# FP4 chains of the last tiles in two PSUM banks, a reordered sync queue, and input loads issued by ScalarE

## The diff under test

SyncE's order is new over the whole kernel: in each step send_o, fetch_o and spread_K now stand first, and store and load_r last. From tile 8 on, the loads of ctx^T and x^T are issued by ScalarE at the end of its step, on its own queue. The ring of residual tiles has 8 places in place of 7. The FP4 chains of tiles LAST - 2 and LAST use bank b_K, those of LAST - 3 and LAST - 1 stay in b_Y; cq and blk have two copies. The orders of the first four tiles and of the last ones are new on all engines.

```diff
-    RING = 7
+    RING = 8
...
-        blk = sb("blk", [P, 8, NB])
-        cq = sb("cq", [P, D])
+        blk = sb("blk", [P, 2, 8, NB])
+        cq = sb("cq", [P, 2, D])
...
+        def bank_Y(t):
+            return b_K if t in (LAST - 2, LAST) else b_Y
+
+        def apart(t):
+            return t >= LAST - 2
...
+            load_half(1, 0, wraw[0], WqT)
+            load_r(0)
             load_half(0, 0, wraw[1], WkT)
-            load_half(1, 0, wraw[0], WqT)
             load_c(0)
+            load_half(1, 1, wraw[0], WqT)
+            load_half(2, 0, wraw[2], WvT)
+            load_half(0, 1, wraw[1], WkT)
+            load_c(1)
             load_x(0)
-            load_half(0, 1, wraw[1], WkT)
-            load_half(1, 1, wraw[0], WqT)
-            load_r(0)
-            load_half(2, 0, wraw[2], WvT)
-            load_c(1)
+            load_half(2, 1, wraw[2], WvT)
             load_qk_bias()
+            load_r(1)
             load_x(1)
...
             for i in range(2, LAST - 3):
-                send_v(i)
-                load_r(i + 2)
-                load_c(i + 3)
+                send_o(i - 1)
+                fetch_o(i - 1)
+                spread_K(i + 1)
+                send_v(i + 1)
+                spread_P(i)
+                fetch_v(i + 1)
                 if i >= 4:
                     store(i - 4)
-                fetch_o(i - 1)
-                fetch_v(i)
-                spread_K(i + 1)
-                spread_P(i)
-                load_x(i + 4)
-                send_o(i)
-            send_v(LAST - 3)
-            load_r(LAST - 1)
-            load_c(LAST)
-            store(LAST - 7)
-            fetch_o(LAST - 4)
-            fetch_v(LAST - 3)
+                load_r(i + 3)
+                if i < 4:
+                    load_c(i + 4)
+                    load_x(i + 4)
...
+            def next_x(t):
+                act.wait_ge(xT_lo, t - 1)
+                act.dma_start(xin[:, t % 2, :], x_T[t]).then_inc(x_in[t % 2], 16)
+
+            def next_c(t):
+                act.wait_ge(cT_lo, t - 1)
+                act.dma_start(cin[:, t % 2, :], ctx_T[t]).then_inc(c_in[t % 2], 16)
...
                 act.wait_ge(ln2_r, 8 * t + 8)
-                if valid(t - 1):
+                if t == 0:
+                    act.wait_ge(wlow_ok, 2)
+                elif apart(t):
+                    act.wait_ge(xdq_ok, t - 1)
+                    act.wait_ge(KA_ok, NT)
+                else:
                     act.wait_ge(xdq_ok, t)
-                else:
-                    act.wait_ge(wlow_ok, 2)
-                act.activation(b_Y[:, :], R[:, t % RING, :], ACT.Identity, bias=w[:, s, 11:12],
+                act.activation(bank_Y(t)[:, :], R[:, t % RING, :], ACT.Identity, bias=w[:, s, 11:12],
                                scale=w[:, s, 12:13]).then_inc(xh2_ok, 1)
 
             def steps_of_y(t):
                 act.wait_ge(y_ok, t + 1)
                 if valid(t - 1):
-                    act.wait_ge(r_ok, t)
-                act.activation(cq[:, :], b_Y[:, :], ACT.Abs, scale=A4).then_inc(cq_ok, 1)
+                    act.wait_ge(r_ok, t - 1 if apart(t) else t)
+                act.activation(cq[:, t % 2, :], bank_Y(t)[:, :], ACT.Abs, scale=A4).then_inc(cq_ok, 1)
 
             def clamp_low(t):
                 act.wait_ge(r_ok, t + 1)
-                act.activation(b_Y[:, :], b_Y[:, :], ACT.Relu, bias=F4_MAX).then_inc(low_ok, 1)
+                act.activation(bank_Y(t)[:, :], bank_Y(t)[:, :], ACT.Relu, bias=F4_MAX).then_inc(low_ok, 1)
...
                 clamp_low(i - 2)
                 keep_o(i)
                 clamp_high(i - 2)
+                next_c(i + 4)
+                next_x(i + 4)
...
                 dve.wait_ge(cl_ok, t + 1)
                 if valid(t - 1):
                     dve.wait_ge(dT_mm, t)
-                dve.scalar_tensor_tensor(out=blocks(xdq[:, :]), in0=blocks(b_Y[:, :]), scalar=F4_MAX,
-                                         in1=per_block(blk[:, 5, :]), op0=ALU.subtract, op1=ALU.mult,
+                dve.scalar_tensor_tensor(out=blocks(xdq[:, :]), in0=blocks(bank_Y(t)[:, :]), scalar=F4_MAX,
+                                         in1=per_block(blk[:, t % 2, 5, :]), op0=ALU.subtract, op1=ALU.mult,
                                          reverse0=True).then_inc(xdq_ok, 1)
 
...
+            first_mask()
             pe.wait_ge(set_dve, 1)
             warm(10, b_PV)
-            first_mask()
             mean_q(0)
             warm(6, b_PV)
             mean_q(1)
             warm(8, b_PV)
             project_K(0)
-            project_K(1)
             project_Q(0)
             project_V(0)
+            project_K(1)
             weight_max_all()
             scores(0)
+            project_Q(1)
             project_V(1)
             project_K(2)
-            project_Q(1)
+            scores(1)
             project_V(2)
             attend(0)
-            scores(1)
...
-            project_o(LAST - 3)
+            project_o(LAST - 5)
+            scores(LAST - 3)
+            attend(LAST - 4)
+            project_Q(LAST - 2)
+            project_K(LAST - 1)
+            feed_forward(LAST - 7)
+            project_V(LAST - 1)
+            project_Q(LAST - 1)
+            scores(LAST - 2)
+            attend(LAST - 3)
+            project_o(LAST - 4)
+            project_K(LAST)
+            transpose_xdq(LAST - 6)
+            project_V(LAST)
             attend(LAST - 2)
-            feed_forward(LAST - 5)
+            feed_forward(LAST - 6)
             scores(LAST - 1)
             project_Q(LAST)
-            transpose_xdq(LAST - 4)
-            feed_forward(LAST - 4)
+            project_o(LAST - 3)
+            transpose_xdq(LAST - 5)
+            pe.wait_ge(Q_raw, NT)
+            warm(5, b_Q)
             project_o(LAST - 2)
             attend(LAST - 1)
             scores(LAST)
-            pe.wait_ge(Q_raw, NT)
-            warm(24, b_Q)
-            transpose_xdq(LAST - 3)
+            feed_forward(LAST - 5)
+            warm(3, b_Q)
+            transpose_xdq(LAST - 4)
+            warm(2, b_Q)
+            feed_forward(LAST - 4)
+            warm(12, b_Q)
             project_o(LAST - 1)
             attend(LAST)
             warm(3, b_Q)
-            feed_forward(LAST - 3)
-            transpose_xdq(LAST - 2)
-            warm(2, b_Q)
             transpose_last_o()
             warm(5, b_Q)
             project_o(LAST)
+            transpose_xdq(LAST - 3)
+            warm(2, b_Q)
+            feed_forward(LAST - 3)
+            warm(11, b_Q)
+            transpose_xdq(LAST - 2)
             warm(2, b_Q)
             feed_forward(LAST - 2)
-            warm(17, b_Q)
+            warm(12, b_Q)
             transpose_xdq(LAST - 1)
-            warm(3, b_Q)
+            warm(2, b_Q)
             feed_forward(LAST - 1)
-            warm(9, b_Q)
+            warm(5, b_Q)
             transpose_xdq(LAST)
             warm(2, b_Q)
             feed_forward(LAST)
```

More of the change, by code:

```diff
@@ L287, in _ @@
             spread_P(1)
+            load_r(4)
+            send_v(2)
             load_x(5)
-            send_o(1)
+            fetch_v(2)
+            load_c(5)
             for i in range(2, LAST - 3):
-                send_v(i)
-                load_r(i + 2)
-                load_c(i + 3)
+                send_o(i - 1)
[4 more added lines that the diff above has]
+                fetch_v(i + 1)
                 if i >= 4:
                     store(i - 4)
-                fetch_o(i - 1)
-                fetch_v(i)
-                spread_K(i + 1)
-                spread_P(i)
-                load_x(i + 4)
-                send_o(i)
-            send_v(LAST - 3)
-            load_r(LAST - 1)
-            load_c(LAST)
-            store(LAST - 7)
-            fetch_o(LAST - 4)
-            fetch_v(LAST - 3)
+                load_r(i + 3)
+                if i < 4:
+                    load_c(i + 4)
+                    load_x(i + 4)
             spread_K(LAST - 2)
-            spread_P(LAST - 3)
-            send_o(LAST - 3)
+            send_o(LAST - 4)
             send_v(LAST - 2)
             load_r(LAST)
-            store(LAST - 6)
-            fetch_o(LAST - 3)
+            fetch_o(LAST - 4)
+            spread_P(LAST - 3)
             fetch_v(LAST - 2)
+            store(LAST - 7)
+            send_o(LAST - 3)
+            send_v(LAST - 1)
             spread_K(LAST - 1)
             spread_P(LAST - 2)
+            fetch_o(LAST - 3)
             send_o(LAST - 2)
-            send_v(LAST - 1)
-            store(LAST - 5)
[L321 to L329, removed]
+            fetch_o(LAST - 2)
+            spread_K(LAST)
+            fetch_v(LAST - 1)
+            spread_P(LAST - 1)
+            send_v(LAST)
+            fetch_v(LAST)
+            send_o(LAST - 1)
+            store(LAST - 6)
+            fetch_o(LAST - 1)
+            spread_P(LAST)
+            store(LAST - 5)
             store(LAST - 4)
@@ L434, in zero_P @@
```

(325 more changed lines are left out.)

95 lines of the change are left out of this document (37 added, 58 removed).

## The computation

```python
def attn(q, k, v, Wq, bq, Wk, bk, Wv, bv, Wo, bo):     # q = layernorm(x), k = v = ctx
    Q = (q @ Wq.T + bq).reshape(bs, sl, 16, 32)        # K and V alike, from ctx
    score = jnp.einsum('bshd,bsgd->bshg', Q, K)        # heads against heads, token by token
    a = jnp.einsum('bshg,bsgd->bshd', jax.nn.softmax(score, axis=-1), V)
    return a.reshape(bs, sl, nf) @ Wo.T + bo

x = x + tanh(g_xattn[0]) * attn(layernorm(x), ctx, ctx, ...)
y = layernorm(x)
# blocks of 16: scale = e4m3(blockmax / (6 * ts)), values rounded to FP4 (0, .5, 1, 1.5, 2, 3, 4, 6)
x = x + tanh(g_ffn[0]) * (dequantised(y) @ dequantised(weight).T * output_scale + bias)
```

## Where the time went without the edit

| | before |
|---|---|
| median of the runs | 540.95 us |
| the profiled execution | 537.56 us, span 535.8 us |
| PE busy | 499.4 us (93%) |
| DVE busy | 422.9 us (79%) |
| POOL busy | 387.6 us (72%) |
| ACT busy | 342.6 us (64%) |
| DMA traffic | 90.19 MB, mean 168 GB/s |
| on the chain that ended last | PE 39%, SPq 31%, DMA 13% |

### Profiler output for the unedited kernel

One profiled execution on the slowest core, in us unless ns is written; L12 is line 12 of the kernel. 1 busy time (PEld: TensorE's weight loads), 2 busy tenths in 40 slices (PEclk: granted clock), 3 DMA queues, 4 the chain that ended last, 5 costly groups with the idle time before them and its releaser, 6 DMA issues.

```text
span 535.8 us, 11602 instructions
## 1 busy us (share of the span) xinstructions
PE 499.4 (93%) x3931; PEld 366.1 (68%) x3962; DVE 422.9 (79%) x755; ACT 342.6 (64%) x859; POOL 387.6 (72%) x431
## 2 busy tenths in 40 slices
PE   7899999999999999999999999999999999997785
PEld 2677777677777677667776777777777777774441
DVE  1799988778788888778888788888888888886663
ACT  3567876666677666566776666666677766655342
POOL 7887787887777777877777777887777778755530
PEclk9999999999999999999999999999999999998897
DMA  7776656666666666667676666667776766554311
GB/s 271 255 207 176 173 160 180 155 162 174 182 188 187 182 176 171 143 155 184 185 192 181 177 183 159 176 172 167 196 182 184 191 184 186 141 132 108 77 39 40
DMA packets 126347, 90.19 MB, mean 168 GB/s; under 512 B 76112, under 2 KB 91984, under 8 KB 126288
## 3 DMA queue, kind: packets, MB, share of 16 engines
q1 hardware_dynamic: 125760, 89.32, 61.6%
q10 hardware_dynamic: 528, 0.13, 0.1%
HBM read 47.73 MB, written 24.90 MB: 136 GB/s over the span
## 4 chain that ended last, share of the span: by engine, by line
PE 39%; SPq 31%; DMA 13%; ACT 5%; issue 5%; POOL 4%; DVE 3%; ACTq 0%; DVEq 0%; POOLq 0%
SPq L213 10%; PE bank L1247 9%; PE bank L1249 8%; PE bank L1248 8%; DMA PBD<-PT 8%; SPq L226 6%; PE bank L1323 6%; SPq L203 6%; PE bank L1356 3%; PE bank L1310 2%; ACT oS L572 2%; DMA o_scratch<-oS 2%; SPq L186 2%; DMA wraw<-in_L_xattn_Wq 2%; SPq L231 1%
## 5 line engine op out<-in xcount | busy, mean ns | idle before, releaser
L372 POOL TENSOR_TENSOR probs<-probs,srec 128x512 f32<-128x512 f32 x32 | 33.6, 1049 | 79.0 <-DVE srec L879 79.0
L612 ACT ACTIVATE bank<-bank 128x512 f32<-128x512 f32 x32 | 18.6, 582 | 81.0 <-DVE bank L957 81.0
L854 DVE STREAM_TRANSPOSE KA<-bank 128x512 f32<-128x512 f32 x32 | 34.5, 1078 | 36.2 <-DMA KBD<-KA 34.2
L1247 PE MATMUL bank<-WTh_o,oTh 128*128 128x512 f32 x128 | 51.9, 406 | 4.2 <-POOL oTl L406 3.6
L1247 PE MATMUL bank<-WTh_q,xTh 128*128 128x512 f32 x128 | 53.9, 421 | 0.2 <-DVE WTl_q L813 0.2
L1247 PE MATMUL bank<-WTh_v,cTh 128*128 128x512 f32 x128 | 52.9, 413 | 0.0
L1247 PE MATMUL bank<-WTh_k,cTh 128*128 128x512 f32 x128 | 51.0, 398 | 1.2 <-DVE KA L854 1.2
L1249 PE MATMUL bank<-WTh_o,oTl 128*128 128x512 f32 x128 | 50.9, 397 | 0.0
L1248 PE MATMUL bank<-WTl_o,oTh 128*128 128x512 f32 x128 | 50.8, 397 | 0.0
L1248 PE MATMUL bank<-WTl_k,cTh 128*128 128x512 f32 x128 | 50.6, 396 | 0.0
L1249 PE MATMUL bank<-WTh_q,xTl 128*128 128x512 f32 x128 | 50.6, 395 | 0.0
(11 more groups left out here) (140 smaller groups left out, 1365.1 us busy)
## 6 DMA issues: line engine op xcount, KB each, us to landing
cin<-in_ctx SPq DMA_DIRECT2D x32, 256.0 KB, 3.5
xin<-in_x_T SPq DMA_DIRECT2D x32, 256.0 KB, 3.0
R<-in_x SPq DMA_DIRECT2D x32, 256.0 KB, 3.1
KBD<-KA SPq DMA_DIRECT2D x128, 64.0 KB, 2.4
v_scratch<-vN SPq DMA_DIRECT2D x32, 256.0 KB, 2.5
VV<-v_scratch SPq DMA_DIRECT2D x32, 256.0 KB, 4.2
out<-R SPq DMA_DIRECT2D x32, 256.0 KB, 3.7
PBD<-PT SPq DMA_DIRECT2D x126, 64.0 KB, 2.0
```

Of the source, the lines that this page charges most:

```text
L854: dve.transpose(by_token(KA[:, :]), heads(b_K[:, :])).then_inc(KA_ok, 1)
L1247: pe.matmul(bank[:, :], h_, WTh[i][:, k, :], start=(k == 0), stop=False)
```

## A guess before measuring

The prediction took TensorE and one late transfer a step (PBD) to bound the middle, and a chain of waits the tail. From 540.95 us it took 8 for the loop and 8 for the tail: 525 us, range 516 to 535.

## On the chip

Run time went up by 2.5%.

The changed kernel takes 554.44 us (median of 4 runs, 551.88 to 558.51) beside 541.37 us for the kernel before (4 runs). The ratio is 1.0254, with a 95% interval of 1.0177 to 1.0331. The forecast was 525 us, counted from 540.95 us, the median of the first three runs of the kernel before. The profiled execution has a span of 550.7 us, 14.9 us more than before.

What follows compares the result with a forecast made beforehand.

Steps and rivals of the forecast that it cites:

- That TensorE and one late PBD copy bound the loop: Loop: attend starts 15.0 us apart, its matmuls need about 14.4; PBD, issued late on the SP queue, ends the 0.6 gap.
- KBD could start some 2 us earlier: Loop: loads leave SP's queue, four issues go behind KBD, PBD issued near 277; 0.3 us in each of 25 steps, 8 us.
- ACT pays 0.9 us of issue a step: Loop: ScalarE issues loads ahead of exponential, with only 0.36 us of slack, so the whole 0.6 us gap is not counted.
- The stated way to a slower kernel: ACT delays PT by 0.5 us or more, loads crowd PBD copies, VectorE limits FP4 chains; near 544 us; slower: 0.05.
- The tail, 8 us: After project_Q(LAST): less work and waiting bring scores(LAST) some 5 us earlier, two banks give perhaps 3 more; counted 8 us.
- 24 warm matmuls: Tail: 24 warm matmuls drop to 5 ahead of scores(LAST), helping it come some 5 us earlier.
- The wait for oTl: Tail: TensorE's wait of 2.75 us for oTl was to be filled by the new order.
- The wait of 4.91 for xdT: Tail: two banks let the last FP4 chains overlap, against this wait of 4.91; perhaps 3 us more gained.
- The head, zero give or take 2: Head: Wk's second half lands later but Q and V follow sooner; net zero, give or take 2 us.

## Afterwards

### Why the prediction was wrong

**The main cause.** In the loop SyncE writes the attention's output to a scratch in HBM (send_o), reads it back as oT (fetch_o), and then issues the copies KBD and PBD, of which TensorE needs the second for attend. The change issues the loads of x^T and ctx^T 0.2 and 0.6 us ahead of send_o, and puts a store and a residual load in front of it too: 1 MB in four transfers of 256 KB. The write then lands after 4.7 us in place of 2.0 (medians in the loop), SyncE waits for it at the head of its queue before it can issue oT, KBD and PBD, and TensorE waits for PBD. The loop's step went from 14.95 to 15.77 us, 18 us over 22 steps. With nothing changed but the two loads issued 3 us later, behind send_o, the landing was 2.0 us, the step 14.71 us, and the kernel took 530.1 us in place of 554.4. The other way round, the kernel before with nothing but its loads moved to that place went from 539.8 to 561.6 us.

**That TensorE and one late PBD copy bound the loop: right.** With the loads issued 3 us later, TensorE's wait for PBD dropped out of its waits between 90 and 455 us, where it had been 5.5 us before and 13.8 after, and the step fell to 14.71 us, 0.3 above the 14.4 that the matmuls were counted at. That is 5.5 us less than before over the 22 steps, where the forecast's 0.3 us a step makes 6.6: what it wanted from the loop was there to be had, but only with the loads elsewhere.

**"KBD could start some 2 us earlier" (0.3 us a step in 25 steps, taken as 8 us): this is the step that failed.** It put the time that send_o's data take to land, and what the moved loads do to it, at nothing. The forecast counted issue time on SyncE's queue and moved KBD forward by the issues taken from between send_o and fetch_o. Those issues were not in the way: fetch_o had to wait 2.0 us for the write's landing anyway, and they filled that time. Taken out, they leave an idle wait: with the loads issued 3 us later, fetch_o came 2.0 us behind send_o (median of the 22 steps) in place of 2.4, and KBD 4.1 in place of 4.9, so with the loads out of the way the new order moved KBD by 0.8 us and not by 2. Issued ahead of send_o, their data lengthen the wait: fetch_o came 4.4 to 4.6 us behind send_o in two steps of the changed kernel, against 2.4 before. In the step from 283.4 us, KBD started 6.4 us after send_o, where in a step of the kernel before (270.6) it was 4.9: later by 1.5 us, not earlier by 2. The order itself was worth having: with the loads out of its way, the new order took 530.1 us, where SyncE's old loop, loads on SyncE, with the same head and tail took 534.6.

**"ACT pays 0.9 us of issue a step": wrong.** ScalarE's two issues, 0.33 and 0.45 us, start while keep_o, its copy of attend's result, still runs (keep_o from 282.75, issues from 282.76 and 283.13). From the start of keep_o to that of exponential it is 3.43 us in both kernels, with a wait of 0.37 us ahead of exponential, against 0.36 before. They cost ScalarE nothing that the trace shows. They cost by when they happen.

**The stated way to a slower kernel had part of it.** It named loads that crowd the PBD copies, ScalarE that delays PT, and a tail without a gain, with 544 us and a chance of 0.05. The crowding was real, but it hit the write to the scratch; PBD's median landing is 2.0 us in both kernels. The chance was far too low for a change that moves 512 KB a step to a new time without looking at what is issued there.

**The tail, 8 us: right in size, and only in part for the reasons given.** From the 27th attend to the end it takes 96.7 us against 104.7. Of the 8.0, 3.5 lie ahead of scores(LAST), the last tile's scores (56.8 us against 60.3 from the 27th attend), where the forecast had 5. It read 24 warm matmuls as standing ahead of scores(LAST); in the kernel before they stand behind it (from 492.65 us, scores(LAST) at 491.44), so dropping them could not bring it earlier. The wait for oTl behind it was not filled, but fell from 2.75 to 1.49 us. Another 3.3 lie between scores(LAST) and the last project_o (16.8 against 20.2 us), all of them behind the start of project_o(LAST-1): from there on the granted clock is 1.00 and was 0.84 before, and a feed-forward and a transpose that stood in this stretch have moved out of it. The last 1.1 lie between there and the end (23.1 against 24.2). The wait of 4.91 for xdT, from which the forecast had 3 us for the two banks, is gone from that stretch, and the longest for xdT is 0.47; but the stretch now holds four feed-forwards in place of three. No run took the banks alone, so what they gave is open.

**The head, zero give or take 2: missed.** The fifth attend is 4.8 us later. Of that, 3.7 are there at the first attend (47.05 against 43.38 us). TensorE waits 2.0 us for Wk's low half and 2.5 for Wq's, where before the waits around its first projections were 1.2 and 0.2. The other 1.2 come between the first and the fifth attend (60.0 against 58.8), with a granted clock of 0.94 from 50 to 80 us, where it was 1.00 before. With SyncE's old loop behind the same head, that stretch was 58.6 us, the clock 1.00 and the fifth attend 1.9 us late. So, as far as one execution of each can tell, the 1.2 us go with what SyncE's loop does in its first steps, and the rest with the head. In the profiled executions of the six kernels with this head the first attend starts between 45.5 and 49.3 us, so the 3.7 are not a sharp figure.

### What to carry to other kernels

An issue that stands between a write and the read that waits for it is free up to the landing time. Taking such issues out bought 0.4 us of the 2.4 between write and read here, and putting bytes just ahead of the write cost 2.7 us of landing on the critical path. Before a load is moved to another queue, find which short transfer the critical loop waits for and when it is issued: the load belongs behind it. Behind the write, ctx^T 1.4 us after it in the kernel before or both loads 2.8 us after it in the kernel that took 530.1 us, the landing stayed at 2.0 us. Here 3 us decided between 530 and 554 us, while the choice of queue, with the loads in the bad place, decided little (551.6 or 554.4).

### What the runs showed of the hardware

- A DMA that ScalarE issues after two activations in program order goes out while the first of them still runs: keep_o starts at 282.75, the issue at 282.76, clamp_high, which stands between them in the program, at 283.24. So "at the end of the step" was in fact ahead of send_o, which waits for keep_o's result until 283.37.
- The time for a write of 256 KB to land followed what was issued shortly before it, on either queue. In the changed kernel the DMA engines moved 245 GB/s between 283.37 and 287.94 us, 1.1 MB in all (245 times 4.57), while 256 KB of them were the write's; with the loads later they moved 136 GB/s in the 2.0 us of the landing. Their busy share in these stretches is 0.75 and 0.36:

```profile
283.37:287.94 4.57, 4.57 (x48) 3.56 (x47) 3.79 (x7) 3.95 (x13) 1.66 (x3) 1.00 0.75 245
```

```profile
273.42:275.42 2.00, 2.00 (x37) 1.49 (x36) 1.58 (x4) 1.84 (x8) 2.00 (x2) 1.00 0.36 136
```

The first row is of the changed kernel, the second of the one with the loads later; the last three columns are the granted clock, the DMA engines' busy share and GB/s. How busy the engines are does not decide it alone. In the kernel before, where the landing is 2.0 us as well, they moved 221 GB/s with a busy share of 0.60 right after send_o at 270.63, but V, the residual tile, ctx^T and the store were issued behind the write:

```profile
270.63:272.60 1.97, 1.97 (x37) 1.48 (x36) 1.40 (x3) 1.81 (x8) 1.55 (x2) 1.00 0.60 221
```
